# Scanning each link mask in three pieces, two rows apart, instead of one piece every six rows

### What is the reference?

```python
h = x @ W
logits = leaky_relu(h[src] @ a_s + h[dst] @ a_d, 0.2)
m = segment_max(logits, dst)          # the greatest logit of each destination
e = exp(logits - m[dst])
denom = segment_sum(e, dst)
out = segment_sum((e / (denom[dst] + 1e-16))[:, None] * h[src], dst) + b
```

### What does the change do?

Every scan is done in three pieces, those of the first chunk and all later ones. In the row loop a piece follows each even row from row 0 to row 40, where before a whole scan followed rows 0, 6, ..., 36. The products go to a scratch tile `junk`, wide enough for a piece, and no longer back into the mask. The maxima of a block are zeroed just before its first piece, in place of one memset for all after `row_terms` used them, and the increment of `link_seen`, which nothing waited for, is gone. A mask buffer is given free by its third piece.

```diff
-        junk, o = view(o, [BLK, 2], fp16)
+        junk, o = view(o, [BLK, THIRDS[2][1]], fp16)
@@
             for l, (ki, fo, W, a_both, _, _, _) in enumerate(att):
-                nc.vector.memset(top_now[:], 0.0)
@@
                 def greatest(c, g, q):
 
-                    first = isinstance(c, int) and c == 0
-                    n0, n = THIRDS[q] if first else (0, NP)
+                    n0, n = THIRDS[q]
                     if q == 0:
                         dve.wait_ge(link_in[g], c * 16 + 16 * (l * CHUNKS + 1))
-                        dve.sem_inc(link_seen, 1)
+                        nc.vector.memset(top_now[:, g, :], 0.0)
                     dve.drain()
-                    link = first_link(g) if first else link_of(g)
-                    last = nc.vector.tensor_tensor_reduce(out=link[:, n0:n0 + n], in0=link[:, n0:n0 + n], in1=ROW1[:, n0:n0 + n], scale=1.0, scalar=0.0,
+                    link = first_link(g) if isinstance(c, int) and c == 0 else link_of(g)
+                    last = nc.vector.tensor_tensor_reduce(out=junk[:, 0:n], in0=link[:, n0:n0 + n], in1=ROW1[:, n0:n0 + n], scale=1.0, scalar=0.0,
                                                           op0=ALU.mult, op1=ALU.max, accum_out=top_now[:, g, q:q + 1])
-                    if n0 + n == NP:
+                    if q == 2:
                         last.then_inc(link_free, 1)
@@
                 def row_terms(c):
-                    nc.vector.memset(top_now[:], 0.0)
@@
                 def chunk(c, last):
                         if not last:
-                            if r % 6 == 0 and r // 6 < CB:
-                                greatest(c + 1, r // 6, 0)
+                            if r % 2 == 0 and r // 2 < 3 * CB:
+                                greatest(c + 1, *divmod(r // 2, 3))
                             if r == 6 * CB - 1:
                                 row_terms(c + 1)
```

More of the change, by code:

```diff
@@ L392, in gnn_kernel @@
         link_free = sem("link_free")
-        link_seen = sem("link_seen")
         c2_ready = sem("c2_ready")
```

### What did one profiled run look like?

How to read it: one execution, slowest core, us unless ns; L and a number is a source line. 1 busy time by engine, 2 the same in 40 slices (tenths; PEclk the granted TensorE clock), 3 DMA queues, 4 the chain that set the end, 5 groups by cost and what they waited for, 6 DMA issues and landing times.

```text
span 4630.1 us, 65434 instructions
## 1 busy us (share of the span) xinstructions
PE 3894.8 (84%) x19205; PEld 2012.9 (43%) x19206; DVE 3468.6 (75%) x5108; ACT 2896.2 (63%) x3241; POOL 522.2 (11%) x1361
## 2 busy tenths in 40 slices
PE   1554999999983699999969989996998998899998
PEld 1443666666652233333423333332333333455555
DVE  4999888988948699998599999878999997311101
ACT  3003676776762699899869999985999998000001
POOL 1003555555520000000000000000000000000000
PEclk9997999999996799999989999998999999999998
DMA  2002434433431844544334545433444442887876
GB/s 66 0 0 74 142 126 140 148 137 128 143 155 67 133 155 159 164 157 152 105 132 146 164 151 164 156 109 117 157 151 152 160 153 70 243 244 222 241 234 192
DMA packets 632579, 660.81 MB, mean 143 GB/s; under 512 B 149703, under 2 KB 597015, under 8 KB 625081
## 3 DMA queue, kind: packets, MB, share of 16 engines
q1 hardware_dynamic: 613515, 525.67, 38.5%
q10 hardware_dynamic: 18864, 132.47, 7.0%
HBM read 520.70 MB, written 137.34 MB: 142 GB/s over the span
## 4 chain that ended last, share of the span: by engine, by line
PE 18%; issue 13%; DVEq 7%; DVE 7%; ACT 5%; ACTq 0%; DMA 0%; SPq 0%
PE psum L1846 12%; DVE sb_arena L1332 5%; ACT sb_arena L2201 4%; DVEq L1335 4%; DVEq L1295 3%; PE psum L1801 3%; DVE sb_arena L1297 2%; PE psum L1812 1%; ACT psum L2193 1%; PE psum L1892 0%; PE psum L1891 0%; DVE sb_arena L1425 0%; PE psum L1875 0%; PE psum L1873 0%; PE psum L1863 0%
## 5 line engine op out<-in xcount | busy, mean ns | idle before, releaser
L1801 PE MATMUL psum<-sb_arena 128*65 128x448 f32 x4116 | 1731.6, 543 | 188.8 <-DVE sb_arena L1332 176.5
L1332 DVE SCALAR_TENSOR_TENSOR sb_arena<-sb_arena 128x896 f32<-128x896 f32 x1029 | 1072.0, 1089 | 208.5 <-ACT sb_arena L2201 191.3
L2193 ACT ACTIVATE psum<-sb_arena,sb_sj 128x896 f32 (+1 forms) x1029 | 1041.0, 1012 | 216.5 <-PE psum L1779 95.4
L2201 ACT ACTIVATE sb_arena<-psum,sb_sj 128x896 f32<-128x896 f32 x1029 | 1020.7, 992 | 101.5 <-PE psum L1812 101.3
L1297 DVE CUSTOM_DVE_ANT_0 sb_arena<-sb_arena 128x6272 uint8<-128x6272 uint8 (+2 forms) x189 | 990.5, 5241 | 74.6 <-DMA sb_arena<-linked 34.0
L1801 PEld LDWEIGHTS psum<-sb_arena 128*65 128x65 f32 x4116 | 557.6, 138 | 881.7 <-issue 502.4
L946 DVE TENSOR_SCALAR sb_arena<-sb_arena 128x392 f16<-128x392 f16 x2352 | 653.6, 346 | 0.0
L1812 PE MATMUL psum<-sb_arena,sb_ones 128*128 128x448 bf16 x2058 | 567.9, 358 | 46.0 <-ACT sb_arena L2170 25.1
L1846 PE MATMUL psum<-sb_arena 128*128 128x448 f16 (+1 forms) x2744 | 543.9, 358 | 33.3 <-DVE sb_arena L1425 22.5
L1595 PE MATMUL psum<-sb_arena 128*128 128x392 f16 x2352 | 476.5, 339 | 75.0 <-DVE sb_arena L946 65.6
L2015 ACT ACTIVATE sb_arena<-psum 128x784 f16<-128x784 f32 x392 | 323.1, 824 | 294.7 <-PE psum L1595 290.6
(11 more groups left out here) (327 smaller groups left out, 2250.8 us busy)
## 6 DMA issues: line engine op xcount, KB each, us to landing
sb_arena<-counts SPq DMA_DIRECT2D x490, 784.0 KB, 6.5
sb_arena<-linked SPq DMA_DIRECT2D x147, 784.0 KB, 7.6
counts<-sb_arena ACTq DMA_DIRECT2D x56, 1344.0 KB, 4.9
linked<-sb_arena ACTq DMA_DIRECT2D x60, 784.0 KB, 3.4
sb_arena<-records SPq DMA_DIRECT2D x784, 6.0 KB, 1.8
counts<-sb_arena ACTq DMA_DIRECT2D x1, 5488.0 KB, 16.5
records<-sb_arena SPq DMA_DIRECT2D x1, 3072.0 KB, 9.8
counts<-sb_arena ACTq DMA_DIRECT2D x14, 112.0 KB, 1.7
```

What stands on the lines that cost most here:

```text
L1332: nc.vector.scalar_tensor_tensor(YE[:, r % RING, :], YE[:, r % RING, :], 1.0, counts_of(g, j), ALU.min, ALU.mult).then_inc(p_ready, 1)
L1801: last = nc.tensor.matmul(psum[0:D + 1, t, 0:HALF], HF[:, r * (D + 1):(r + 1) * (D + 1)], YE[:, r % RING, t * HALF:(t + 1) * HALF], start= ...
L2193: nc.scalar.activation(stage_of(odd, r), of.rearrange("p (t d) -> p t d", t=2), ACT.Relu, bias=sj8[:, r:r + 1], scale=1.0 - SLOPE).then_in ...
L2201: nc.scalar.activation(YE[:, r % RING, :].rearrange("p (t d) -> p t d", t=2), stage_of(odd, r), ACT.Exp, bias=sj2[:, r:r + 1]).then_inc(e_ ...
```

### How fast was the old version?

| what | value |
|---|---|
| time, median of 3 runs | 4631.94 us (4615.25 to 4632.01) |
| profiled execution, its own time | 4632.01 us, span 4630.1 us, mean granted TensorE clock 0.952 |
| busy over the span: TensorE, VectorE, ScalarE | 3894.8 us (84%), 3468.6 us (75%), 2896.2 us (63%) |
| mask scans (L1297), 189 instructions | 990.5 us, mean 5241 ns |
| products with the counts (L1332), 1029 instructions | 1072.0 us, mean 1089 ns, 208.5 us idle before |
| relu stages (L2193) and exponentials (L2201), ScalarE | 1041.0 us and 1020.7 us |
| gathers (L1801), TensorE, 4116 matmuls | 1731.6 us, 188.8 us idle before |
| a mask load, 784 KB, issue to landing | 7.6 us |

### What did the forecast say?

The 18 chunk steps of the three attentions bound the time, neither VectorE nor ScalarE alone; 3 to 4 us of smoothing is paid back by 4.3 us of added VectorE work, leaving steps about 106 us: 4634 us, range 4606 to 4668.

### Faster or slower?

The kernel now needs 0.85% more time.

The kernel takes 4667.77 us, median of 5 runs (4656.12 to 4670.95), against 4628.95 us before on the same chips: ratio 1.0085, 95% interval 1.0068 to 1.0101. It is slower by 0.85%. The profiled execution has a span of 4661.5 us against 4630.1 us, at a mean granted TensorE clock of 0.955 against 0.952.

The account below looks back on a forecast made before the run.

Parts of the forecast that it names:

- What bounds the step: In the 18 chunk steps of 106.0 us: VectorE's work about 101.4 us, ScalarE's about 102.4; neither sets the time alone.
- The fixed cost of a piece: In each chunk step: three pieces 7.38 us against 6.81 us whole, 4.0 us a step, plus 0.3 us for memsets.
- What the spreading gives back: In each chunk step: stalls removed, VectorE almost without idle time at 105.7 us of work, smoothing worth 3 to 4 us.
- The case against: At the chunk's seam: VectorE still starved about 1.5 us a step, 107.2 to 107.5 us, 4657 us; chance 0.25.
- The masks: Link buffers in the chunk step: free four rows later, still eight rows (17 us) before use, against 7.6 us of landing.

### Why was the prediction wrong?

The prediction gave 4634 us, no change, with 4606 to 4668 us as range. The kernel took 4667.8 us, 0.85% more, at the very end of that range. The main cause: splitting every scan in three raised VectorE's own time by 3.6 us in each of 18 chunk steps (the 49 rows, one for each block of 128 sources, between one computation of the row of terms, `row_terms`, and the next; own time is the step less VectorE's waits for exponentials), and spreading the pieces took only 1.9 us of its waiting away, since VectorE is still starved at the seam of two chunks (the last rows of one, the first of the next).

- **What bounds the step: right in part.** The prediction had neither engine setting the time alone, and before neither VectorE (101.4 us of own time) nor ScalarE (about 102.4 us) filled the step of 106.0 us. With the splitting alone, pieces back to back, VectorE's own time rose to 105.3 us, the step to 109.7 us and the kernel to 4702.4 us. From 105.7 us of VectorE work against ScalarE's 102.4 us the prediction then inferred that VectorE would hardly wait; that inference is the step that failed (below).
- **The fixed cost of a piece: right in kind, a little too high.** Forecast were 4.0 us a step for 14 more pieces and 0.3 us for the memsets, 4.3 us in all; measured were 3.6 us, 0.26 us for each of the 14. The memset cost nothing: the piece starts 0.13 to 0.14 us after the product, with it and without. With halves in place of thirds VectorE's own time fell by 2.0 us a step for seven pieces, about 0.28 us each. A piece of 2048 columns lasts 2291 ns and a whole scan of 6272 columns 6692 ns, so a column takes 1.042 ns and an instruction 157 ns beyond its columns; the rest of the 0.28 us is the 0.13 us until the products are through, less what overlaps. The Trainium skill, on the page "VectorE: DVE Perf Modes", section "The TRN2 errata — SBUF-src ops pay a fixed extra latency per instruction", tells of a measured fixed term of about 150 cycles in a VectorE instruction, at 0.96 GHz. The trace agrees with it for this multiply and maximum: 157 ns are 151 such cycles.
- **What the spreading gives back: wrong, and this is the step that failed.** The prediction let VectorE run almost without idle time: 105.7 us of work in a step of about 106 us, so that nearly all of its wait of 4.6 us would be gone. Measured were 2.7 us of wait left. Taken alone, the spreading gave 2.0 us (109.7 to 107.7 us with the same pieces). It gave 1.4 us against the kernel before (104.6 against 106.0 us) in a kernel that leaves 156 columns out of every piece in the row loop (its results are others), which brings VectorE's own time back to 101.9 us. That kernel took 4614.9 us, 0.27% less than before: the spreading works, at less than half of the size forecast. In it VectorE had 3.1 us less of its own time than with the change, the step was 3.1 us shorter, and the wait was 2.7 us all the same: the wait is set at the seam, not by the amount of work.
- **Why the wait stays.** The engine with the most work isn't the pacing one in all of the step. The last piece, one product and `row_terms` make 6 us with one row in them; TensorE's gather of row 42 waits 1.45 us for that (a gather is the matmul that adds VectorE's product of a row to the sums). Behind it VectorE does a row in about 1.0 us, while TensorE takes 1.9 us and ScalarE 2.06 us, and at the seam the new row of terms has to be turned by TensorE and copied by ScalarE as well. Eight rows without a scan use up the lead of the other two engines, and row 0 is 2.45 us late. With `row_terms` two rows later the wait fell from 2.7 to 1.0 us and the step to 106.1 us; with the gathers five rows behind the additions instead of four, to 0.9 us and 105.8 us, the kernel at 4635.4 us. In both VectorE did the same work. A step of 105.8 to 106.1 us is just what the prediction had expected of the change; the change needs one of these two for it.
- **The case against, as forecast: near the truth.** It named the shorter scan-free tail and a starved seam, with 1.5 us of wait, a step of 107.2 to 107.5 us and 4657 us. The place was right; the wait was 2.7 us and the step 107.7 us. It deserved more than the chance of 0.25: the timeline of the kernel before has four waits of 0.85 to 1.52 us at the end of a scan-free tail of 12 rows, and the change leaves a tail of eight.

```profile
1967.73 1.09 DVE L1332 SCALAR_TENSOR_TENSOR sb_arena<-sb_arena 128x896 f32<-128x896 f32 x1 [0.85 <-ACT sb_arena L2201]
1969.78 1.09 DVE L1332 SCALAR_TENSOR_TENSOR sb_arena<-sb_arena 128x896 f32<-128x896 f32 x1 [0.96 <-ACT sb_arena L2201]
1971.92 1.09 DVE L1332 SCALAR_TENSOR_TENSOR sb_arena<-sb_arena 128x896 f32<-128x896 f32 x1 [1.04 <-ACT sb_arena L2201]
1974.54 1.09 DVE L1332 SCALAR_TENSOR_TENSOR sb_arena<-sb_arena 128x896 f32<-128x896 f32 x1 [1.52 <-ACT sb_arena L2201]
```

- **The masks: right.** A mask's buffer comes free four rows later, and in no step of the row loop does VectorE wait for one; a load takes 4.5 us to land, by the median.
- **What was not in the sum.** In the first step of each attention VectorE's wait for exponentials hardly fell (8.3 to 7.0, 6.0 to 5.8 and 7.2 to 7.0 us), and it pays nearly the whole fixed cost: +2.9, +3.7 and +4.1 us. In the step in which ScalarE's loop over the chunks turns back, once in each attention, ScalarE stands 11.0 us in the three together, against 3.2 us before, waiting for nothing that the profile shows. Against this stand 11.5 us less outside the steps, of which the cause is open.

Of the 31.4 us between the profiled executions, 20.7 us are the 12 plain steps at 1.5 to 1.9 us, 10.8 us the three first ones and 11.5 us the three with the turn, less the 11.5 us outside: this is shown by the starts of `row_terms`. Why the turn of the loops costs more isn't shown; a likely reason stands below.

### What carries over to other kernels?

When an engine's long instruction is split to smooth a pipeline, price the pieces from start to start and not by their durations alone (here 0.26 to 0.28 us for each added piece, of which 0.16 us show in the durations), and don't credit the smoothing with all idle time of that engine: ask at which point of the cycle the wait stands, and who paces there. Here idle time at the seam of a loop was not filled by work moved into it, since the other engines had just restarted (a piece of 2.2 us put there gained nothing); most of it went away when they were let further ahead (one row of lag, 1.9 us a step) or when a block of small dependent instructions ahead of the seam was moved away from the last long one (1.6 us a step).

### What did the runs show of the hardware beyond what was expected?

ScalarE's loop over the chunks turns back once in each attention, and the first instruction behind it waits for nothing that the profile names. Before, and with the three pieces back to back, this is 1.0 to 1.1 us each time; in every kernel with the pieces spread it is 3.4 to 5.2 us. The lines are the waits of ScalarE between 1500 and 3900 us (total, times, longest), in the kernel before (where the profile puts the second turn, 0.99 us, down to ScalarE itself, so that it is missing here), in the one with back-to-back pieces, in the changed one and in the one with five rows of lag:

```profile
ACT psum L2193 <- issue: 2.2, 2, 1.1
```
```profile
ACT psum L2190 <- issue: 3.3, 3, 1.1
```
```profile
ACT psum L2189 <- issue: 11.0, 3, 3.8
```
```profile
ACT psum L2189 <- issue: 14.8, 3, 5.2
```

The steps with the turn are 2.4, 0.8 and 0.9 us longer than their neighbours before (the second against a neighbour of 105.9 us), and 2.4, 2.7 and 5.2 us after.

The trace holds more of it. From the branch that ends ScalarE's loop to the next instruction of its sequencer 2.4 to 2.5 us pass in the kernel before and in the one with back-to-back pieces, 4.1 to 4.4 us in the changed one and 5.3 to 5.8 us with five rows of lag. Within each of these stretches one packet of 8 KB starts on the queue that the profile calls "instruction": 0.9 us behind the branch before, 2.4 to 2.8 us behind it with the change. The core's transfers differ in these stretches. Each line ends with the granted clock, the DMA share and GB/s; they are the stretch of the first attention's turn before and with the change:

```profile
1859.70:1862.10 2.40, 2.40 (x9) 0.98 (x8) 1.44 (x2) 1.64 (x2) 0.00 (x0) 1.00 0.21 87
```
```profile
1862.10:1866.20 4.10, 3.71 (x17) 1.38 (x15) 2.69 (x3) 0.88 (x1) 0.00 (x0) 1.00 0.67 244
```

In the other two attentions the DMA share is 0.26 and 0.25 before and 0.65 with the change; with five rows of lag it is 1.09 to 1.10 in all three. So the instructions behind the branch come later where more data is being loaded. That they wait for these loads is likely, but no run moved one without the other. Part of the difference is overlap: before, the branch stands 0.7 us ahead of the last exponential, so that most of the stretch passes behind it; with the change both start together (1861.97 and 1862.04 us).

The costliest turn of the changed kernel, the third, met a lower clock as well. TensorE had stood idle for 3.74 us, and from 3531 to 3534 us its granted clock was 0.50, the 1.2 GHz level; its two additions there took 0.93 us together instead of 0.54 us. At the first two turns it had stood idle for 3.52 and 3.79 us, and the granted clock just behind was 1.00.

```profile
3531.00:3534.00 3.00, 2.83 (x5) 1.06 (x6) 1.12 (x2) 2.60 (x4) 0.00 (x0) 0.50 0.38 86
```
